# Reordering the first batch of a graph-attention kernel: loads in turns, weight quads earlier, three buffers for turned x

### What does this kernel compute?

```
Wh = einsum('bnd,od->bno', x, W)                    # x (8,2048,256), W (256,256)
s1, s2 = Wh @ a1, Wh @ a2
e = leaky_relu(s1[:, :, None] + s2[:, None, :], 0.2)
e = where(adj > 0, e, -9e15)                        # adj (8,2048,2048)
h = einsum('bij,bjd->bid', softmax(e), Wh)
out = layernorm(x + h)                              # eps 1e-5, no affine
```

### What does the change do?

Loads: x and adjacency quads of the first group are issued in turns; the residual rows of group 0 and the fourth quad of group 1 move ahead of the loads that wait. VectorE makes its two masks earlier (before tile 0's low values and after tile 1), and the weight quads come at tiles 5, 8, 11, 14, ahead of the tile's low values, where they came at 5, 8, 12, 15 behind them. The last fold and pack follow the loop. `xT` has three buffers. ScalarE stores the score rows 1 and 2 at tiles 10 and 13 (before: 8 and 12) and makes one mask at tile 11 (before: 12). TensorE transposes the first code pair after tile 4, the third before quarter 2 of the first step.

```diff
--- before.py
+++ after.py
@@ -81,6 +81,7 @@
     STEPS = B * NT
     GROUPS = B * GN
     XS = 3
+    XT = 3
     assert GN == 4 and NT == 4 * TQ and GR == 512
 
     xf = x.rearrange("b n d -> (b n) d")
@@ -110,7 +111,7 @@
         xg = sb("xg", [P, XS, R, D])
         xr = sb("xr", [P, 2, R, D])
         wt_hl = sb("wt_hl", [P, 2, KB, PM], F16)
-        xT = sb("xT", [P, 2, 2, KB, P], F16)
+        xT = sb("xT", [P, XT, 2, KB, P], F16)
         yb = sb("yb", [P, 2, R, D])
         dj = sb("dj", [P, 2])
         qc = sb("qc", [P, STEPS, 2])
@@ -314,12 +315,16 @@
                     sp.wait_ge(xT_ps, (X - (3 if X > 6 else 4)) * 4 + 4)
                 sp.dma_start(home, x_rows(X)).then_inc(signal, 16)
 
+            def load_residual(X):
+
+                sp.dma_start(xr[:, X % 2], x_rows(X)).then_inc(xr_in[X % 2], 16)
+
             for X in range(4):
                 load_x(X)
+                load_quad(0, X, 0)
+            load_residual(0)
+            load_x(4)
             for c in range(4):
-                load_quad(0, c, 0)
-            load_x(4)
-            for c in range(3):
                 load_quad(1, c, c + 1)
 
             def group(b, gp, gpar, par):
@@ -335,15 +340,15 @@
 
                 for c in range(4):
                     X, slot = (G + 2, 3) if c == 0 else (G + 3, c - 1)
-                    if X < GROUPS:
+                    if 1 < X < GROUPS:
 
                         load_quad(X, slot, G * 4 + c + 8)
-                    if c == 1 and G < GROUPS - 1:
+                    if c == 1 and 0 <= G < GROUPS - 1:
 
                         wait(sp, mean_ok, G * 4)
-                        if G < 1:
-                            sp.wait_ge(xT_ps, G * 4 + 16)
-                        sp.dma_start(xr[:, (gpar + 1) % 2], x_rows(G + 1)).then_inc(xr_in[(gpar + 1) % 2], 16)
+                        if G == 0:
+                            sp.wait_ge(xT_ps, NT)
+                        load_residual(G + 1)
 
             group(-1, 1, 1, 1)
             run(group)
@@ -463,11 +468,12 @@
                     mm = pe.transpose(ps_x[n % 2][:, kb * P:(kb + 1) * P], home[:, n % R, kb * P:(kb + 1) * P], ident[:])
                 mm.then_inc(xT_ps, 1)
 
-            def project(i):
-
+            def project(n):
+
+                i = n % 2
                 for kb in range(KB):
                     for xp, wp in PARTS:
-                        mm = pe.matmul(ps_w[i][:, 0:PM], xT[:, i, xp, kb, :], wt_hl[:, wp, kb, :],
+                        mm = pe.matmul(ps_w[i][:, 0:PM], xT[:, n % XT, xp, kb, :], wt_hl[:, wp, kb, :],
                                        start=(kb == 0 and xp + wp == 0), stop=(kb == KB - 1 and wp == 1))
                 mm.then_inc(wh_ps, 1)
 
@@ -499,14 +505,15 @@
                     if n + 2 <= NT:
                         x_tile(n + 2)
                     wait(pe, lo_ok, n - 1)
-                    project(n % 2)
+                    project(n)
+                    if n == 4:
+                        code_pair(0, 0, 0)
                     if n == 5:
 
                         pe.wait_ge(words_ok, 1)
                         for i in range(TQ):
                             mm = pe.transpose(acc[0][:, i * P:(i + 1) * P], words[:, i, 0:1].broadcast_to([P, P]), ident[:])
                         mm.then_inc(row_ps, 1)
-                        code_pair(0, 0, 0)
                     if n == 10:
                         code_pair(1, 1, 2)
 
@@ -526,10 +533,10 @@
                     if at.proj:
 
                         pe.wait_ge(lo_ok, n - 1)
-                        project(c % 2)
+                        project(n)
                     wait(pe, z_ok, s - 1)
                     for q in range(4):
-                        if s == 0 and q == 3:
+                        if s == 0 and q == 2:
                             code_pair(2, 0, 4)
                         if c == 0:
                             pe.wait_ge(w_ok, G * 4 + q + 1)
@@ -589,8 +596,8 @@
             def x_high(n):
 
                 act.wait_ge(xT_ps, n + 1)
-                wait(act, wh_ps, n - 1)
-                nc.scalar.activation(xT[:, n % 2, 0], ps_x[n % 2][:, 0:KB * P].rearrange("p (k o) -> p k o", k=KB),
+                wait(act, wh_ps, n - XT + 1)
+                nc.scalar.activation(xT[:, n % XT, 0], ps_x[n % 2][:, 0:KB * P].rearrange("p (k o) -> p k o", k=KB),
                                      ACT.Copy, scale=XW_SCALE).then_inc(xT_hi_ok, 1)
 
             def values(n):
@@ -664,10 +671,10 @@
 
                         act.wait_ge(row_ps, 1)
                         nc.scalar.activation(s1r[:, 0], acc[0][:], ACT.Copy).then_inc(s1_in[0], 16)
-                    if n in (8, 12):
-                        store_row(n // 4 - 1)
-                    if n in (5, 8, 12, 14, 15):
-                        mask_quad((5, 8, 12, 14, 15).index(n) + 2)
+                    if n in (10, 13):
+                        store_row((10, 13).index(n) + 1)
+                    if n in (5, 8, 11, 14, 15):
+                        mask_quad((5, 8, 11, 14, 15).index(n) + 2)
 
             first_batch()
 
@@ -742,9 +749,9 @@
             def x_low(n):
 
                 dve.wait_ge(xT_hi_ok, n + 1)
-                nc.vector.scalar_tensor_tensor(out=xT[:, n % 2, 1],
+                nc.vector.scalar_tensor_tensor(out=xT[:, n % XT, 1],
                                                in0=ps_x[n % 2][:, 0:KB * P].rearrange("p (k o) -> p k o", k=KB),
-                                               scalar=XW_SCALE, in1=xT[:, n % 2, 0],
+                                               scalar=XW_SCALE, in1=xT[:, n % XT, 0],
                                                op0=ALU.mult, op1=ALU.subtract).then_inc(xT_ok, 1)
 
             def value_low(n):
@@ -863,24 +870,23 @@
 
             def first_batch():
 
+                first_mask(0)
                 for n in range(NT):
                     if n + 2 <= NT:
                         x_low(n + 2)
+                    if n in (5, 8, 11, 14):
+                        first_quad((5, 8, 11, 14).index(n))
                     value_low(n)
+                    if n == 1:
+                        first_mask(1)
                     if n == 2:
-                        first_mask(0)
-                    if n == 4:
-                        first_mask(1)
                         fold(0, 0)
                         pack(0, 0)
                     if n == 9:
                         fold(1, 1)
                         pack(1, 1)
-                    if n == 15:
-                        fold(2, 0)
-                        pack(2, 0)
-                    if n in (5, 8, 12, 15):
-                        first_quad((5, 8, 12, 15).index(n))
+                fold(2, 0)
+                pack(2, 0)
 
             first_batch()
 
```

### What did one profiled run look like?

One profiled execution on the slowest core, in us unless ns is written; L12 is line 12 of the kernel. 1 busy time (PEld: TensorE's weight loads), 2 busy tenths in 40 slices (PEclk: granted clock), 3 DMA queues, 4 the chain that ended last, 5 costly groups with the idle time before them and its releaser, 6 DMA issues.

```text
span 837.1 us, 16211 instructions
## 1 busy us (share of the span) xinstructions
PE 805.8 (96%) x5266; PEld 523.8 (63%) x5266; DVE 757.9 (91%) x1759; ACT 628.2 (75%) x1160; POOL 195.6 (23%) x742
## 2 busy tenths in 40 slices
PE   5579999999999999999999999999999999999996
PEld 4446666666666666666666666666666666666663
DVE  4879999999999999999999999999999999999962
ACT  5677878878778787787887877878778788777622
POOL 0002222122222222222222222222222222222222
PEclk9899999999999999999999999999999999999999
DMA  9699999999898888988888898878888787788300
GB/s 312 208 201 295 244 234 235 269 272 266 236 220 249 235 264 265 259 217 213 260 251 261 266 238 232 238 227 262 264 262 234 211 224 239 239 253 241 124 26 26
DMA packets 139989, 194.06 MB, mean 232 GB/s; under 512 B 20992, under 2 KB 70400, under 8 KB 139904
## 3 DMA queue, kind: packets, MB, share of 16 engines
q1 hardware_dynamic: 106640, 176.18, 73.8%
q10 hardware_dynamic: 33264, 16.84, 7.0%
HBM read 176.16 MB, written 16.84 MB: 231 GB/s over the span
## 4 chain that ended last, share of the span: by engine, by line
PE 92%; DMA 2%; DVE 1%; ACT 1%; issue 0%; POOL 0%; SPq 0%; POOLq 0%; ACTq 0%; DVEq 0%
PE acc L478 52%; PE acc L479 26%; PE ps_w L470 9%; PE ps_x L463 3%; DMA xr<-in_x 2%; PE ps_c L488 2%; DVE w L852 0%; ACT mask L622 0%; DVE ps_e L843 0%; DVE mask L821 0%; DVE yb L795 0%; ACT sq L643 0%; PE ps_w L543 0%; POOL rs L429 0%; SPq L308 0%
## 5 line engine op out<-in xcount | busy, mean ns | idle before, releaser
L478 PE MATMUL acc<-v,w 128*128 128x512 f16 x2048 | 671.9, 379 | 0.5 <-DVE w L852 0.5
L479 PE MATMUL acc<-v,w 128*128 128x256 f16 x2048 | 558.0, 272 | 0.0
L852 DVE SCALAR_TENSOR_TENSOR w<-s1r,words,ps_e 128x512 f32<-128x512 f32 x512 | 348.4, 744 | 5.8 <-issue 0.4
L478 PEld LDWEIGHTS acc<-v,w 128*128 128x128 f16 x2048 | 200.2, 98 | 230.1 <-DVE w L852 0.7
L622 ACT ACTIVATE mask<-adj_q,consts 128x2048 uint8<-128x2048 int32 x126 | 326.5, 2591 | 10.8 <-DMA adj_q<-in_adj 9.5
L479 PEld LDWEIGHTS acc<-v,w 128*128 128x128 f16 x2048 | 200.3, 98 | 23.6
L636 ACT ACTIVATE upper<-acc 128x256 f32<-128x256 f32 x128 | 48.9, 382 | 118.3 <-PE acc L479 118.3
L470 PE MATMUL ps_w<-wt_hl,xT 128*128 128x258 f16 x768 | 110.5, 281 | 4.5 <-DVE v L754 4.4
L425 POOL TENSOR_SCALAR ve<-ssq 128x1 f32<-128x1 f32 x128 | 24.4, 190 | 333.4 <-ACT sq L643 333.4
L843 DVE TENSOR_SCALAR ps_e<-ps_c,bits 128x256 int32<-128x256 int32 x192 | 98.9, 546 | 0.0
L782 DVE TENSOR_TENSOR z<-acc,upper 128x256 f32<-128x256 f32 x128 | 54.3, 424 | 44.2 <-ACT upper L636 41.2
(11 more groups left out here) (66 smaller groups left out, 412.9 us busy)
## 6 DMA issues: line engine op xcount, KB each, us to landing
adj_q<-in_adj SPq DMA_DIRECT2D x128, 1024.0 KB, 12.1
xr<-in_x SPq DMA_DIRECT2D x33, 512.0 KB, 14.4
out_y<-yb ACTq DMA_DIRECT2D x32, 512.0 KB, 13.7
xg<-in_x SPq DMA_DIRECT2D x31, 512.0 KB, 10.1
s1r<-s_rows SPq DMA_DIRECT2D x31, 256.0 KB, 9.6
s_rows<-words ACTq DMA_DIRECT2D x31, 2.0 KB, 10.8
w_sb<-in_L_gnn_W SPq DMA_DIRECT2D x1, 256.0 KB, 2.8
a_sb<-in_L_gnn_a SPq DMA_DIRECT2D x1, 2.0 KB, 2.7
```

Of the source, the lines that this page charges most:

```text
L478: pe.matmul(acc[c % 2][:], w_half[:, gpar, t, HIGH, rows], vt, start=(t == 0), stop=False)
L479: mm = pe.matmul(acc[c % 2][:, 0:D], w_half[:, gpar, t, LOW, rows], vt[:, 0:D], start=False, stop=(t == NT - 1))
L852: last = nc.vector.scalar_tensor_tensor(out=w[:, slot, c * TQ + j], in0=s1r[:, slot], scalar=words[:, (first + c) * TQ + j, 1:2], in1=edge ...
```

### How fast was the old version?

| what | value |
|---|---|
| time of the profiled execution | 838.9 us |
| its span | 837.1 us |
| TensorE matmul busy | 805.8 us (96%) |
| VectorE busy | 757.9 us (91%) |
| ScalarE busy | 628.2 us (75%) |

### What was expected?

TensorE, busy 20.00 of 20 us, was taken to bound the steady stage. Gains of nearly 6 us, less 1 to 1.5 for the late score row, took about 4.7 off 839.0: 834.3 us, range 831.3 to 837.3.

### What happened to the run time?

About level: a run takes 0.21% more time than it did.

The changed kernel took 839.5 us (median of 19 runs, 838.18 to 840.63) against 837.23 us before (836.07 to 839.84, 19 runs beside them): ratio 1.0021, 95% interval 1.0012 to 1.003. It is slower by about 0.2%. The profiled execution took 839.43 us with a span of 837.6 us.

What follows compares the result with a forecast made beforehand.

Steps and rivals of the forecast that it cites:

- the start of aggregation near 45 us: Before aggregation, sixteen tiles' projection: masks at the front, three buffers and earlier quads start it near 45, gaining about 3 us.
- VectorE's gaps: VectorE before aggregation: front masks, three buffers for turned x and earlier quads fill them; about 3.6 us per quad.
- the instant at which TensorE reaches the third row tile's code transposes: End of TensorE's last sizeable idle stretch, at 62.74; the new time is the old less what this moves.
- The waits behind the start: TensorE's 0.5 us wait for the fourth quad and 2.35 us before the third row tile's transposes both go.
- The deduction for the late score row: Score row stored two tiles later lands around 51, VectorE could use it near 49; 1 to 1.5 us off the gain.
- The strongest way to the slower side: Score row lands at 57 us, longer wait at third tile's transposes, 841 us; slower by over 0.2% given 0.05.
- The residual rows: Their load no longer ends late, removing VectorE's 2.21 us wait, which became TensorE's 2.35 us before the third row tile.

### Why was the prediction wrong?

**The main cause.** The changed kernel is slower because the fourth weight quad stands ahead of tile 14's low values. This quad holds the weights of tiles 12 to 15 and so needs tile 15's `words`. In the changed kernel VectorE waited 3.36 us for them and worked 2.64 us on the quad, and only then made the low value that TensorE's next projection waits for. TensorE stood idle for 6.20 us and aggregation started at 51.00 us instead of 47.84. With that quad alone put back behind the last tile's low values and all the rest of the change kept, the kernel took 835.14 us (ratio to the kernel before 0.9962) where the changed kernel took 839.5 us (ratio 1.0021), and aggregation started at 45.08. The kernel before with only that quad moved ahead took 842.44 us, ratio 1.0044.

**The step that failed.** The prediction was 834.3 us, 4.7 us less than the 839.0 us it counted from. It went through VectorE's order with the durations of its rows and set the start of aggregation near 45 us, 3 us earlier than before, with the fourth quad now in front of that start. It summed what VectorE has to do and did not ask for each input when it is ready. The weights read `words`; those come from GpSimd, from ScalarE's `qc` of the group's last tile; and ScalarE's order put a mask of 2.56 us between tile 14's and tile 15's values. The kernel before had hidden this, since its quad came behind tile 15. The third quad, moved in the same way ahead of tile 11's low value, waited 0.71 us for its words. Of the 6.0 us between 45 and 51.00, 3.36 is this wait. The other 2.6 us is the quad itself, which the prediction thought to fit into VectorE's gaps: VectorE makes tile 14's low value at 43.26 without the quad in front and at 49.20 with it; this difference of 5.94 us is the wait and the weights, 3.36 + 2.64 us, to within 0.06. So the gain of 3 us was not there even with the words on time: without the wait the start would have been near 47.6 us, an estimate from 51.00 less 3.36, about where it was before. Moving ScalarE's mask behind tile 15's values cut the wait to 1.52 us, the start to 49.15 and the time to 838.16 us (ratio 0.9994).

**What was right.** The prediction took the time to follow the instant at which TensorE reaches the third row tile's code transposes. It does: in all eight traces the kernel ended 774.0 to 774.6 us after it. The waits behind the start did go: TensorE has no idle time from 51.00 to the third row tile, where it had 0.51 and 2.35 us before. The second of these the late start would nearly have covered even without the earlier residual load: VectorE's residual add ran at 60.91 us, and the old load had let it run at 61.15. The forecast of a start at 45 and of a time of 834.3 us is nearly met by the kernel with the fourth quad put back (45.08 and 835.14 us), but that agreement is luck: the forecast had the quad in front of the start, and with the quad behind it the quad and its unpacking cost TensorE 1.24 and 1.01 us of waits inside its first row tile instead.

**The deduction for the late score row was not needed.** The prediction took off 1 to 1.5 us because the later store would make VectorE wait for the row's load. The store left at 32.46, the load was issued at 42.24 and landed near 50.9, as forecast, but VectorE, which the prediction thought ready for the row near 49 us, took up the row's first quad only at 56.10, and its idle time of 3.48 us ahead of that was ended by TensorE's code transposes, not by the load. Nor did it wait in the kernel with the fourth quad put back, where the row's first quad began at 53.03, right behind its unpacking. The strongest way to the slower side that the prediction named, this load landing at 57 us, did not happen either. The later store is even worth something: the changed kernel with the stores put back at tiles 8 and 12 took 841.91 us (ratio 1.0046), and the store's issue then took 3.65 us of ScalarE's queue and ScalarE stood idle for 3.27 us before the mask behind it.

**The residual rows.** That an early load of them ends the wait of VectorE's residual add, and with it the 2.35 us of TensorE, is shown where aggregation does not start late. With that load and the later store put on the kernel before, the add ran at 59.64 us without a wait and TensorE reached the third row tile's transposes at 61.19, where the kernel before had 61.15 and 62.74. With the early load alone the trace cannot tell: aggregation started 2.40 us later than in the profile of the kernel before, behind an issue of the score row's store of 2.85 us instead of 1.19, and the add came at 61.74, when the old load would have landed too. That the time falls by as much is not shown either: with the early load alone the kernel took 839.05 us, ratio 1.0006 with an interval from 0.9993 to 1.0019, and with the later store as well 837.58 us, ratio 0.9993, still no measurable difference. The executions of the kernel before spread over more than 3 us (836.07 to 839.84, median 837.23), and the profile and the 839.0 us that the prediction counted from are both of the upper end; how often its waits are as long as in that profile was not measured.

**The clock is a second, small term that the prediction left out.** TensorE starts aggregation at half clock after its idle time of 6.20 us: the first aggregation matmul took 0.63 us, later ones 0.38, and the way to the third row tile, less idle times, took 12.54 us instead of 12.04, so some 0.5 us. By the matmuls' own starts it is nearer 0.8: the first three pairs took 0.64 us each, later ones 0.33, while the kernel before lost some 0.2 us in its first pair (0.52 us). With the fourth quad put back, aggregation began at full clock (0.38 us for its first matmul). The Trainium skill, "TensorE: Matmul & The Clock Gate", section "What's actually happening", says that the array's clock is 1.2 GHz when it has been idle and 2.4 GHz once it has been busy; the granted clocks here, 0.50 from 47 to 53 us and 1.00 from 55 us, agree.

### What carries over to other kernels?

Before work is moved ahead in an in-order engine's list, write down for each of its inputs which engine makes it and what stands before that in the maker's own list; the sum of the mover's durations says nothing on this. Whatever stands behind the moved piece waits with it, so a piece that needs the newest result belongs behind the small work that others wait for. And a wait seen in one profile is a gain only if the executions agree on it: where their times spread by more than the wait is long, as here by 3.8 us against 2.35, take it as an upper bound. That a wait is gone after a change proves nothing for the change while the engine that waited also comes later.

### What did the runs show that was not expected?

The issue of a 2 KB store on ScalarE's queue can hold ScalarE itself for microseconds. It took 1.19 us in the kernel before (issued at 28.42), 2.85 us with early residual rows (28.79) and 3.65 us in the changed kernel with early stores (26.12), but 0.43 us in the changed kernel (32.46) and 0.38 us when issued near 41 us. The Trainium skill, "DMA: Bandwidth & Descriptors", section "Issuing engines are not separate DMA queues", says that transfers issued by different engines run on the same DMA engines, and that the time to initiate one "is usually small relative to the DMA itself". In the changed kernel the trace agrees, with 0.43 us of issue against 9.8 us from issue to landing; with early stores it was 3.65 of 12.3 us, no small part, and the long issues left ScalarE idle for 0.82 to 3.27 us. Running loads alone don't explain it: the loads moved 383 GB/s between 32 and 34 us in the changed kernel, when the issue took 0.43 us, and 386 GB/s between 28 and 30 us when it took 2.85. Nor does it take an issue of SyncE's queue at the same time: with early residual rows the last one before the store had ended at 24.95, and the store's issue began at 28.79. What in the queues holds the issue was not tried.

A start 1.85 us earlier was worth only 0.70 us at the third row tile when ScalarE's mask was moved: the granted clock was 0.50 from 51 to 53 us in both kernels and near full only from 53 to 55 us (0.85, and 0.97 in the changed kernel), so that much of the time won was spent at half clock.
